# Graph attention on eight cores: the first weight block loaded in halves, the last unit's transposition split between two ways, one Q eviction moved, and a new order of the tail

### What is the reference?

```python
# x: 128 x 128 x 512 f32, adj: 128 x 128 x 128 int32, 16 heads of 32
q, k, v = heads(x @ Wq + bq), heads(x @ Wk + bk), heads(x @ Wv + bv)
scores = einsum('bhqd,bhkd->bhqk', q, k) / sqrt(32)
scores = where(adj[:, None] == 0, -inf, scores)
out = einsum('bhqk,bhkd->bhqd', softmax(scores, -1), v)
y = x + out.reshape(b, s, 512) @ Wo + bo
result = layernorm(y, -1, eps=1e-5)          # no scale, no shift
```

### What does the change do?

The first block of Wk is loaded, and split into high and low parts, in two halves, with chunks 0 and 1 of x between them. `q_out(2)` on ScalarE stands before `xT_high(1, 2)` and `exps(1, 3)` instead of behind them. In the last unit, batches 0 and 1 go by blocks and DMA with GpSimd's division (so K is evicted in two layouts there, and only two plain masks are made), and batches 2 and 3 stay with TensorE's transposes. The order of work of all engines in units 14 and 15 and in the tail is new, and unit 14's attention output is written to another bank. The small matmuls between the first projections' chunks go from 2, 1, 1 to 1, 3, 1.

```diff
         def ot_bank(u, half=None):
-            if half == 1:
-                return scores[:, HC - 1, :]
-            return oy_bank[:] if u < LAST - 1 else kq_bank[:]
+            if u == LAST and half == 0:
+                return kq_bank[:]
+            return oy_bank[:] if u < LAST - 1 else scores[:, HC - 1, :]
...
+        def by_blocks(u, i):
+
+            return u < LAST or i < GB // 2
+
+        def t_count(i):
+            return i - GB // 2 + 1
...
+            load_first_half(0)
+            load_x(0, 0)
+            load_x(0, 1)
+            load_first_half(1)
+            load_x(0, 2)
+            load_x(0, 3)
             load_weight(Q, Wq, 0)
...
-            for b in range(FINAL - GB, FINAL):
+            store(FINAL - GB)
+            move_blocks(LAST, 0)
+            for b in range(FINAL - GB + 1, FINAL):
                 store(b)
...
+            normalise(LAST, 0)
             rows_low(FINAL)
+            normalise(LAST, 1)
+            add_bo(FINAL + 2)
+            add_bo(FINAL + 3)
             rows_low(FINAL + 1)
+            rows_low(FINAL + 2)
             inverse_deviation(FINAL - 2)
-            rows_low(FINAL + 2)
             rows_low(FINAL + 3)
             inverse_deviation(FINAL - 1)
             final_scales(FINAL)
...
+                cut = TOK if u < LAST else TOK // 2
+                last = nc.scalar.activation(
+                    k_all[:, u % 2, :cut].rearrange("p (i b r) -> p i b r", b=P // BLK, r=BLK),
+                    kq_bank[:, :cut].rearrange("p (i r b) -> p i b r", b=P // BLK, r=BLK),
+                    ACT.Identity, bias=bias(K, c))
+                if cut < TOK:
+                    last = nc.scalar.activation(k_all[:, u % 2, cut:], kq_bank[:, cut:],
+                                                ACT.Identity, bias=bias(K, c))
+                last.then_inc(k_ready, 1)
...
+            first_high(0)
+            xT_high(0, 0)
+            xT_high(0, 1)
+            first_high(1)
+            xT_high(0, 2)
+            xT_high(0, 3)
...
             exps(1, 2)
+            q_out(2)
             xT_high(1, 2)
             exps(1, 3)
-            q_out(2)
             xT_high(1, 3)
             evict_v(1, B)
...
             exps(LAST, 0)
+            rows_high(FINAL)
             exps(LAST, 1)
-            rows_high(FINAL)
-            rows_high(FINAL + 1)
             exps(LAST, 2)
             oT_high(LAST - 1)
             exps(LAST, 3)
+            rows_high(FINAL + 1)
             rows_high(FINAL + 2)
             rows_high(FINAL + 3)
-            for i in range(GB):
-                probsT_out(LAST, i)
+            probsT_out(LAST, 2)
+            probsT_out(LAST, 3)
             oT_high(LAST, 0)
             oT_high(LAST, 1)
...
+            inverse_sums(LAST - 1, 3)
+            turn(LAST - 1, 2)
+            residual_of(LAST - 1, B)
+            turn(LAST - 1, 3)
             masked_scores(LAST, 0)
             maxima(LAST, 0)
             masked_scores(LAST, 1)
-            turn(LAST - 1, 3)
+            oT_low(LAST - 2)
+            maxima(LAST, 1)
+            inverse_sums(LAST, 0)
             masked_scores(LAST, 2)
             masked_scores(LAST, 3)
-            maxima(LAST, 1)
             maxima(LAST, 2)
+            inverse_sums(LAST, 1)
             maxima(LAST, 3)
+            turn(LAST, 0)
+            turn(LAST, 1)
+            oT_low(LAST - 1)
+            normalise(LAST, 2)
+            normalise(LAST, 3)
             residual(FINAL - 1)
-            normalise(LAST, 0)
             statistics_of(LAST - 1, B)
-            normalise(LAST, 1)
-            oT_low(LAST - 1)
             moments_of(FINAL - 1)
             mean_and_variance(FINAL - 1)
-            normalise(LAST, 2)
-            normalise(LAST, 3)
-            for b in range(FINAL - GB, FINAL):
-                result(b)
+            result_of(LAST - 1, A)
             oT_low(LAST, 0)
+            result_of(LAST - 1, B)
             oT_low(LAST, 1)
+            result(FINAL - 1)
...
                 if u == LAST - 1:
+                    pe.wait_ge(masked, GB * NU)
+                if u == LAST:
                     pe.wait_ge(y_added, FINAL)
...
-                keep_clock((2, 1, 1, 0)[c])
+                keep_clock((1, 3, 1, 0)[c])
...
             output_projection(FINAL, None, (0, 1))
             pe.wait_ge(masked, GB * NU)
             output_projection(FINAL + 1, None, (0, 1))
+            attention_out(LAST - 1)
             output_projection(FINAL + 2, None, (0, 1))
-            attention_out(LAST - 1)
             output_projection(FINAL + 3, None, (0, 1))
+            add_rows(FINAL)
+            probs_transposed(LAST, 2)
             output_projection(FINAL, None, (2,))
+            probs_transposed(LAST, 3)
             output_projection(FINAL + 1, None, (2,))
-            probs_transposed(LAST, 0)
-            probs_transposed(LAST, 1)
+            attention_out(LAST, 0)
             output_projection(FINAL + 2, None, (2,))
-            probs_transposed(LAST, 2)
-            probs_transposed(LAST, 3)
-            add_rows(FINAL)
+            attention_out(LAST, 1)
             output_projection(FINAL + 3, None, (2,))
-            attention_out(LAST, 0)
-            attention_out(LAST, 1)
-            for b in range(FINAL + 1, NB):
-                add_rows(b)
-            for b in range(FINAL, NB):
-                output_projection(b, None, (3,))
+            add_rows(FINAL + 1)
+            add_rows(FINAL + 2)
+            output_projection(FINAL, None, (3,))
+            output_projection(FINAL + 1, None, (3,))
+            add_rows(FINAL + 3)
+            output_projection(FINAL + 2, None, (3,))
+            output_projection(FINAL + 3, None, (3,))
```

More of the change, by code:

```diff
@@ L53, in gnn_attention @@
     LAST = NU - 1
-    FIRST_T = LAST
     BLK = 32
@@ L111, in gnn_attention @@
         x_loaded = [[sem(f"x{i}_loaded{c}") for c in range(KC)] for i in range(2)]
+        wk_half_loaded = [sem(f"wk_half_loaded{i}") for i in range(2)]
+        wk_half_hi, wk_half_lo = sem("wk_half_hi"), sem("wk_half_lo")
         w_loaded = [[sem(f"w{w}_loaded{i}") for i in range(KC)] for w in "kqvo"]
@@ L151, in w_staged, with half_block @@
             return (rows[:, GB + 1, :], x_raw[:, 0, :], x_raw[:, 1, :], w_raw[:])[i]
+        def half_block(i):
+            return slice(i * D // 2, (i + 1) * D // 2)
         def bias(w, c):
@@ L242, in splits_x @@
                     if u == (KC - 1 + min(c, 2) if g == 2 else KC * (g - 1) - 2 + c)]
-        def t_count(u, i):
-            return GB * (u - FIRST_T) + i + 1
+        def by_blocks(u, i):
+            return u < LAST or i < GB // 2
+        def t_count(i):
+            return i - GB // 2 + 1
         def probsT_blocks():
@@ L273, in move_blocks, with load_first_half @@
                                      "p b i j c -> p (b i j c)")).then_inc(moved[half], 16)
+            def load_first_half(i):
+                sp.dma_start(w_staged(K, 0)[:, half_block(i)], Wk[0, :, half_block(i)]
+                             ).then_inc(wk_half_loaded[i], 16)
             def load_weight(w, dram, i):
@@ L295, in store @@
                 sp.dma_start(out[b], row_cells(b)).then_inc(rows_stored[row_slot(b)], 16)
-            load_weight(K, Wk, 0)
-            for c in range(KC):
-                load_x(0, c)
+            load_first_half(0)
[4 more added lines that the diff above has]
+            load_x(0, 3)
             load_weight(Q, Wq, 0)
@@ L325, in _ @@
                     store(o_batch(u - 1, A))
-                if u <= FIRST_T:
-                    move_blocks(u - 1, 0)
+                move_blocks(u - 1, 0)
                 for g, c in splits_x(u - 1):
@@ L332, in _ @@
                         load_x(g + 1, c - 2)
-                if u <= FIRST_T:
-                    move_blocks(u - 1, 1)
+                move_blocks(u - 1, 1)
                 if u == 2:
@@ L374, in plain_mask @@
             def plain_mask(i):
-                if i == 0:
+                if i == GB // 2:
                     pool.wait_ge(masked, GB * (NU - KC))
@@ L443, in _ @@
                     w_low(O, 1)
-                if u < FIRST_T:
-                    normalise(u, 0)
+                normalise(u, 0)
                 if o_batch(u - 1, B) is not None:
                     inverse_deviation(o_batch(u - 1, B))
-                if u < FIRST_T:
-                    normalise(u, 1)
+                normalise(u, 1)
                 if u == 2:
@@ L453, in _ @@
                     inverse_deviation(o_batch(u, A))
-                if u < FIRST_T:
-                    normalise(u, 2)
+                normalise(u, 2)
                 if u == 2:
                     w_low(O, 3)
-                if u < FIRST_T:
-                    normalise(u, 3)
-                for b in o_batches(u + 1) if u < LAST - 1 else ():
+                normalise(u, 3)
+                for b in o_batches(u + 1) if u < LAST - 1 else range(FINAL - 1, FINAL + 2):
                     add_bo(b)
@@ L469, in _ @@
```

(72 more changed lines are left out.)

### Where does the old version spend its time?

How to read it: one execution, slowest core, us unless ns; L and a number is a source line. 1 busy time by engine, 2 the same in 40 slices (tenths; PEclk the granted TensorE clock), 3 DMA queues, 4 the chain that set the end, 5 groups by cost and what they waited for, 6 DMA issues and landing times.

```text
span 235.0 us, 5389 instructions; the slowest of 8 cores (233.7 to 235.0 us)
## 1 busy us (share of the span) xinstructions
PE 223.1 (95%) x1844; PEld 179.0 (76%) x1844; DVE 187.2 (80%) x352; ACT 163.1 (69%) x620; POOL 131.5 (56%) x151
## 2 busy tenths in 40 slices
PE   7699998999999999999999999999999999999970
PEld 7578776787788878788787878788787878776850
DVE  2439899957796979998895949998895949898972
ACT  4559989795979786749295875749295765739612
POOL 1050545676557668776548357756348453798812
PEclk9999999999999999999999999999999999999995
DMA  6999643098948684767656525354347805243044
GB/s 129 270 309 306 194 98 84 9 189 241 254 119 205 108 184 124 191 169 197 158 114 158 128 65 122 104 143 131 85 100 160 233 15 123 58 99 84 23 159 179
DMA packets 29115, 34.18 MB, mean 145 GB/s; under 512 B 3360, under 2 KB 20768, under 8 KB 29088
## 3 DMA queue, kind: packets, MB, share of 16 engines
q1 hardware_dynamic: 29088, 33.84, 56.6%
HBM read 13.90 MB, written 4.19 MB: 77 GB/s over the span
## 4 chain that ended last, share of the span: by engine, by line
PE 87%; DVE 4%; ACT 3%; DMA 2%; issue 2%; POOL 0%; SPq 0%; POOLq 0%; DVEq 0%; ACTq 0%
PE pT_bank L855 35%; PE kq_bank L855 34%; PE scores L918 7%; PE oy_bank L951 6%; DMA probsT<-xT 2%; PE oy_bank L855 2%; ACT probs L529 1%; DVE moments L715 1%; PE scores L855 1%; DVE probs L656 1%; PE pT_bank L929 1%; PE scores L991 1%; ACT oT_hi L544 1%; DVE oT_lo L699 0%; ACT xT_hi L550 0%
## 5 line engine op out<-in xcount | busy, mean ns | idle before, releaser
L384 POOL TENSOR_TENSOR probs<-probs,inv_sum 128x512 f32<-128x512 f32 x60 | 63.4, 1061 | 78.9 <-DVE inv_sum L676 78.9
L529 ACT ACTIVATE probs<-probs,neg_max 128x128 f32<-128x128 f32 x256 | 99.1, 393 | 9.8 <-DVE neg_max L664 9.8
L529 ACT ACTIVATION_READ_ACCUMULATOR probs<-probs,neg_max 128x1 f32 x256 | 49.2, 192 | 0.0
L664 DVE TENSOR_REDUCE neg_max<-probs 128x4 f32<-128x512 f32 x64 | 43.7, 685 | 2.1
L683 DVE STREAM_TRANSPOSE turned_probs<-probs 128x512 f32<-128x512 f32 x60 | 41.6, 693 | 4.3 <-POOL probs L384 2.4
L656 DVE TENSOR_TENSOR probs<-scores,mask_add 128x512 f32<-128x512 f32 x64 | 42.8, 671 | 0.9 <-PE scores L918 0.9
L503 ACT ACTIVATE k_all<-kq_bank,bias_cols 128x512 f32<-128x512 f32 x16 | 11.0, 687 | 32.6 <-PE kq_bank L855 31.8
L855 PE MATMUL kq_bank<-xT_hi,wk_hi 128*128 128x512 f32 x64 | 26.7, 417 | 1.9 <-DVE xT_lo L641 1.9
L855 PE MATMUL pT_bank<-wv_hi,xT_hi 128*128 128x512 f32 x64 | 25.4, 397 | 0.0
L855 PE MATMUL kq_bank<-xT_lo,wk_hi 128*128 128x512 f32 x64 | 25.2, 394 | 0.0
L855 PE MATMUL pT_bank<-wv_lo,xT_hi 128*128 128x512 f32 x64 | 25.0, 391 | 0.0
(11 more groups left out here) (127 smaller groups left out, 432.5 us busy)
## 6 DMA issues: line engine op xcount, KB each, us to landing
probsT<-turned_probs SPq DMA_DIRECT2D x120, 128.0 KB, 2.7
rows<-x SPq DMA_DIRECT2D x16, 256.0 KB, 4.6
result<-rows SPq DMA_DIRECT2D x16, 256.0 KB, 2.5
x_raw<-xT SPq DMA_DIRECT2D x8, 256.0 KB, 4.2
probsT<-xT SPq DMA_DIRECT2D x4, 256.0 KB, 5.9
adj_in<-adj SPq DMA_DIRECT2D x16, 64.0 KB, 5.8
probs<-Wv SPq DMA_DIRECT2D x4, 256.0 KB, 8.6
rows<-xT SPq DMA_DIRECT2D x4, 256.0 KB, 8.2
```

The costliest lines, as they stand in the source:

```text
L384: nc.gpsimd.tensor_tensor(probs[two][:, heads(i), :], probs[two][:, heads(i), :], inv_sum[:, two, heads(i)].unsqueeze(2).broadcast_to([P, ...
L529: last = nc.scalar.activation(probs[two][:, h, :], probs[two][:, h, :], ACT.Exp, bias=neg_max[:, two, h:h + 1], accum_out=exp_sum[:, two, ...
L664: nc.vector.tensor_reduce(neg_max[:, two, heads(i)], probs[two][:, heads(i), :], axis=AX_X, op=ALU.max, negate=True).then_inc(max_ready, 1)
```

### How long did it take before?

| what | before |
|---|---|
| median of 3 runs | 236.91 us |
| profiled execution, its own time | 236.96 us |
| span of its slowest core (core 2) | 235.0 us |
| TensorE matmul busy | 223.1 us, 95% |
| VectorE, ScalarE, GpSimd busy | 187.2 us, 163.1 us, 131.5 us |
| granted TensorE clock, eight cores | 0.990 to 0.995 |
| chain that ended last | 87% TensorE |
| DMA of probsT from turned_probs, issue to landing | 2.7 us, median of 120 |
| one GpSimd 128x512 division, one GpSimd bias add | 1061 ns, 1290 ns |

### What did the forecast say?

The prediction took TensorE, busy for 223.1 of 235.0 us, to bound the kernel. Gains of 1.0 (Q), 0.1 (start) and 1.0 us (tail) sum to 2.1 us, so 236.9 - 2.1 = 234.8 us, within 234.0 to 236.1 us.

### Faster or slower?

Run time stayed within half a per cent, down by 0.47%.

The kernel after takes 235.93 us (median of 20 runs) against 236.83 us before; the ratio is 0.9953, 95% interval 0.9941 to 0.9965, so it is faster by 1.1 us, or 0.5%; the medians alone differ by 0.9 us. In one of the 20 executions of either kernel some cores ran in a slower state of the chip, and the ratio leaves these out. The forecast was 234.8 us, within 234.0 to 236.1 us.

The account below looks back on a forecast made before the run.

Parts of the forecast that it names:

- The moved Q: At unit 2's scores: with ScalarE's third Q eviction earlier, TensorE's 1.03 us idle wait goes, gaining 1.0 us.
- TensorE's limit behind it: After unit 2's scores: TensorE stays the limit, so the 1.0 us gained there is expected to be kept.
- The start: First loads and projections: chunk 3 and the first Q can't begin much earlier, so only 0.1 us is gained.
- the bytes ahead of x's last chunk and of Wq: Start: these stay the same, and ScalarE had waited 0.28 and 0.26 us for both, so little is gained.
- The tail: Kernel's end: fewer transposes and a new order let the four last statistics start earlier, gaining 1.0 us.
- The last four statistics: Kernel's end: they were to start about 1.0 us earlier than 225.91 us.
- Leaving out eight transposes: Tail, TensorE: eight of the sixteen transposes go, one group of 1.03 us.
- The blocks of unit 15: Tail, batches 0 and 1: blocks land near 219 us, in time for attention output, which before started at 222.51 us.
- The masks: Unit 15, VectorE: they end about 1 us later, holding TensorE about as long as the reordered last projections save.
- The sum over one core: Whole kernel: gains of 1.0, 0.1 and 1.0 us add to 2.1 us, taken from 236.9 us.
- The way to a slower kernel that the forecast named: Tail: TensorE waits for late last blocks and masks some 2.8 us beyond the count, ending at 237.6 us; slower had chance 0.05.

### Why the forecast had the direction right and twice the size

The kernel became faster by 1.1 us, where 2.1 us were forecast. The main causes of the gain are two: the moved Q eviction, which alone gave 1.3 us, and the new tail, which alone gave 0.64 us. Half of the forecast gain did not arrive: the new start cost the middle core 0.2 to 0.45 us in place of giving 0.1 us, the slowest core gained less than the middle one, and TensorE's last code load moved behind the end of the work.

- **The moved Q, forecast 1.0 us: right.** TensorE had waited 1.03 us for ScalarE's third Q before unit 2's scores. With that eviction alone moved ahead of a copy and four exponentials the kernel took 0.9944 of the time before (0.9926 to 0.9962), and the stretch from unit 0's scores to unit 2's fell from 22.75 us or more to 21.7 us on every core. That TensorE's limit behind it would keep the gain held too: from unit 2's scores to unit 15's it was 165.4 us on five of eight cores before, and on seven of eight after.
- **The start, forecast 0.1 us gained: wrong in sign on the cores.** The forecast said that the bytes ahead of x's last chunk and of Wq stay the same, so that only little could be won; that held, and with the start alone changed the first Q starts at the same 11.5 us in the median core. The middle core lost 0.16 us by it alone, and gained 0.36 us and 0.45 us when it was put back in the kernel after and in the kernel after with eight idle matmuls. The kernel's own time shows it in none of the three pairs beyond its interval (1.0014 with 0.9999 to 1.0029 for the start alone). The traces show two things that the forecast left out. First, the first chunk's matmuls: in the three kernels with halves they start later than 6.66 us on 10 of 24 cores, in the five with one load on 1 of 40 (the bound was set with the traces in sight). When TensorE goes idle ahead of the first or second chunk, its clock can still be at the lower level, or fall back to it, and the matmuls come 0.43 us apart in place of 0.23 us until 10.8 us or later: on 4 of 24 cores with halves and on 2 of 40 with one load, too few to say that the halves cause it. One of them is the slowest core after, where the higher level began at 10.8 us and the start took 18.12 us in place of 17.10 us. Part of that is the new count of small matmuls, which was changed together with the halves: the six records between chunks 1 and 2 held chunk 2 for 1.06 us, where two at the same spacing would take 0.43 us (an estimate). Second, Wv: ScalarE waited 0.84 us for it in the mean core with halves and 0.40 us with one load (three and five traces; by trace 0.77 to 0.88 us, and 0.14 to 0.72 us), and on the nine cores with Q moved where it waited over 1 us, seven of them with halves, the stretch from unit 0's scores to unit 2's is 0.1 to 1.1 us longer than 21.7 us. Why x's first chunk and Wv land later with halves is not shown.
- **The tail, forecast 1.0 us: right on the cores where no blocks came late, by steps that were partly others.** The last four statistics start 1.0 to 1.1 us earlier, counted from unit 15's scores, on the four cores that didn't wait for blocks; they end 0.84 us earlier, as they now take 3.53 us in place of 3.31 us, and some 0.2 us more is gained behind them. With the tail alone the middle core gained 1.06 us. Leaving out eight transposes gave 0.88 us for the forecast 1.03 us: two groups of eight, each followed after 0.79 us, became two of four, each followed after 0.35 us. The blocks of unit 15 came in time, as forecast, 0.8 to 1.0 us ahead of TensorE's use on all cores. The masks ended 0.8 us later, as forecast, but held TensorE for 0.2 us and not for a microsecond, so that step had a right cause and a wrong size. Two waits were not in the forecast. TensorE's old wait for the low part of unit 14's attention output, 0.33 to 0.61 us on every core, is gone; a wait of 0.17 us for such a low part is new. And the blocks of unit 14 come late on four of eight cores, which take 0.2 to 0.6 us longer there than the others, 0.44 us of it seen as idle time on the slowest. The order puts that attention output ahead of a projection of two chunks that had covered it, 7.8 us after unit 15's scores in place of 8.3 us. The last transfer of these blocks is issued at 4.6 to 4.7 us on all eight, and takes 2.9 to 3.1 us to land on four cores and 3.7 to 4.1 us on the others. Why it takes longer there is not shown.
- **The sum over one core taken for the kernel: the step that failed most.** The forecast added up one core's path. On the middle core it was nearly right: 1.8 us gained over 19 executions, 234.53 to 232.73 us (1.65 us against the 234.38 us that the kernel before showed in a later set). Of this, 0.35 us was lost since the slowest core lies further from the middle one (0.92 us in place of 0.57), and 0.26 us outside the spans. The second was tested: with eight idle matmuls at TensorE's end, which only make its code longer, the last code load of 16 KB came again inside the span on all cores, and the time less the slowest span fell from 2.30 us to 1.82 us, the kernel's ratio from 0.9953 to 0.9928. The first is not settled: late first chunks, waits for K and waits for unit 14's blocks all fall on some cores and not on others, but the distance is as wide without the new start (1.15 us over 6 executions), and with the tail alone it did not grow (0.55 us), so neither alone is its cause.
- The way to a slower kernel that the forecast named, last blocks that land too late, did not come about: those of unit 15 were early enough on all cores.

The Trainium skill, page "Runtime: NRT & Kernel Launch", section "Instruction fetch mechanics", says that an engine's code is loaded in 16 KiB blocks over a DMA queue of its own while it runs, and that crossing a block's border is mostly hidden. The trace agrees for TensorE inside the span, with 15 loads of 16,384 bytes in the kernel before and no wait that the profile puts down to them; at the end of the kernel the time outside the span moved with the last load.

### What carries over to other kernels?

Read the forecast for the middle core and the slowest one apart, over several executions: a wait that depends on when a transfer lands falls on some cores only, and a kernel on eight cores pays for the slowest. When a few instructions are taken from a kernel whose whole gain is half a per cent, look where the last code loads of the engine fall; here one that slid behind the end of the work went with a quarter to half a microsecond, and some idle instructions brought it back. An eviction that a saturated TensorE waits for goes ahead of every ScalarE instruction that has slack: this was the one part that kept all of its gain.

### What did the runs show of the hardware?

TensorE's last code load (queue q8, 16 KB) came at 222 to 226 us with 1844 to 1854 matmul records in the kernel. With 1836 or 1838 it came within the span on 6 of 24 cores only, and the time between the slowest span and the kernel's time then varied from 1.75 to 3.5 us, in place of 1.74 to 2.19 us.

TensorE's clock rose to its higher level between 4.4 and 7.7 us on 60 of the 64 cores traced, after small matmuls that run from 1.5 us on. On the slowest core after, an idle stretch of 0.53 us came at 6.2 us, before it had risen, and it rose at 10.8 us; three more cores like it rose at 11.0 to 11.1 us. On two of the 60 it fell again, at 8.9 us behind idle stretches of 1.27 and 0.30 us and at 9.2 us in an idle stretch of 2.20 us, and rose at 12.3 and 12.6 us. At the lower level large matmuls start 0.43 us apart in place of 0.23 us, and the small records 0.213 us in place of 0.11 us.

The profile's column of the granted clock does not show this at the start of a kernel, as it reads 1.00 where the trace has no record of the clock yet. Windows of one microsecond on the slowest core after, with PE's busy time, that of weight loads, VectorE, ScalarE and GpSimd, then the granted clock, the DMA share and GB/s:

```profile
7.00:8.00 1.00, 1.00 (x3) 0.81 (x3) 0.45 (x1) 0.92 (x3) 0.00 (x0) 1.00 0.94 293
8.00:9.00 1.00, 1.00 (x5) 0.81 (x5) 1.00 (x3) 1.00 (x2) 0.00 (x0) 1.00 1.07 318
```

In the first of them the matmuls start at 7.25 and 7.67 us, 0.42 us apart as printed, where 0.23 us is usual at the higher level, and still the column reads 1.00. The Trainium skill, page "TensorE: Matmul & The Clock Gate", Part 1, gives 426.7 ns from one 512-column matmul to the next at 1.2 GHz and 215.7 ns at 2.4 GHz; the 426 to 427 ns here agree with the first, and the 0.23 us is a little above the second.
